# Dense head's one-hot rows: one set a slot from a bf16 number line, summed and taken a slot later, and the dense passes dealt anew

## The chip, the core and the metric

The kernel runs on one core of a Trainium2 chip, in one launch. The metric is the device time of that launch in microseconds (us); the kernel before takes 9077.14 us, the median of three runs. The core has five engines that run side by side and wait for each other through semaphores: TensorE (PE in the profile, its weight loads PEld), VectorE (DVE), ScalarE (ACT), GpSimd (POOL) and SyncE (SP, which here only starts DMAs).

## The reference

For each of 16 batches of 512 tokens by 128 features, the reference does two layers.

- A graph layer: `x = x + relu(LN(x) @ W_upd + mean over neighbours of LN(x) @ W_msg + bias)`.
- A product-key attention layer with 8 heads. For each token and head, two score vectors of 128 (one for each half of the key) give their top 16 each; the 256 sums of pairs give a final top 16 with softmax weights; the key and the value of the token are the weighted sums of 16 rows of two tables of 8 x 16384 rows. Then causal softmax attention over the 512 tokens with those keys and values, and a projection by `Wo`, summed over the heads: `x = x + ...`.

## The kernel before

**Work and stages.** A batch has 28 *slots*: 7 heads x 4 tiles of 128 tokens. In a slot, 16 indirect DMAs of GpSimd (line 396) gather the 16 table rows of each of the 128 tokens into one of three `got` buffers; TensorE sums them with their weights into `comb_ps` (line 658, the "combine"); then come the key's transpose, the scores, the softmax, the values and the projection of this tile. In the same slot VectorE ranks the scores of the next head: in the even slots of a head (t = 0, 2) it starts the ranking of two tiles, in the odd ones (t = 1, 3) it finishes them and publishes their table row numbers (`rows`, line 1129). So the rows of slots 4, 5 come at the end of slot 1, those of slots 6, 7 at the end of slot 3, and so on. GpSimd waits for two things before a slot's gathers: its `rows`, and the combine that frees its `got` buffer (`got_back`, three slots earlier, two at the places where batches meet).

**The eighth head is dense.** Its tables aren't gathered but multiplied as a whole: 128 *passes* a batch, each for two of the 128 keys. A pass is four products on VectorE (`weigh`, line 1220, `wide` from counts, ranks and ScalarE's exponentials of line 785), four transposes on TensorE (`turn`, line 505), ScalarE's copy (line 720, `wideT`) and four products with the table (`multiply`, line 519). The plan `MIDDLE` says how many passes each slot has at each of its five places (`w[0]` to `w[4]`): THREE, FOUR, FIVE, SIX are such rows of five. The last batch has its own plan, `ENDING`.

**The one-hot rows.** Before its passes, each half batch of the dense head needs four *sets*, two tiles by two sides. A set is 16 instructions on VectorE (`hit`, line 1184): the number line `iota_f` (128 numbers, fp32) compared with one of the 16 winning indices and multiplied by its weight, into `hits` (bf16). TensorE sums the 16 rows by 16 products with a bf16 identity (`add_hits`, line 495) into a corner of `comb_ps`, and VectorE takes the sum (`take_sum`, lines 1203 and 1206). The table `HITS` says in which slot: sets 0 and 1 of the second half in slot 4, sets 2 and 3 in slot 8; those of the next batch's first half in slots 24 and 26. In these slots `hit_part` puts a quarter of each set behind `w[0]`, `w[1]`, `w[2]` and `w[3]`; TensorE sums both behind `w[4]`, before the values; VectorE takes both at the slot's end. The combine of a later slot waits for the sums taken so far, as both write `comb_ps`. For the very first half (function `first`), the four sets stand ahead of batch 0, one after the other with nothing between them: hits, sum, take.

**What sets the order.** Each engine's program is written out by hand in the order of the slots; there is no scheduler. An engine that waits holds all that is behind it.

Of the kernel before, what the change touches and what calls it, by code (L numbers as in the profile page):

```python
# [10 lines left out]
P = 128  # L11
# [31 lines left out]
MIDDLE = [  # L43
    FIVE, FOUR, FOUR, THREE,
    SIX, FOUR, FIVE, THREE,
    SIX, FIVE, FIVE, FOUR,
    SIX, FIVE, FIVE, THREE,
    SIX, FOUR, FIVE, FOUR,
    SIX, FOUR, FIVE, THREE,
    SIX, FIVE, FOUR, THREE]  # L50
ENDING = [
# [14 lines left out]
PREP = {1: 0, 0: 20}  # L66
HITS = {1: {4: (0, 1), 8: (2, 3)}, 0: {24: (0, 1), 26: (2, 3)}}

# [48 lines left out]
def program(nc, x, adj, w_msg, w_upd, bias, wqpk_t, keys_t, wq, table, dense, wo, out):  # L117
# [24 lines left out]
    iota_i = sb("iota_i", [P, NKEYS], I32)  # L142
    iota_f = sb("iota_f", [P, NKEYS])

    x_in = sb("x_in", [P, T, D])
# [259 lines left out]
    def _(pe):  # L405
# [82 lines left out]

        def add_hits(b, half, g, ahead=0):

            m = b * 8 + (half * 4 + g)
            pe.wait_ge(hits_ready, m + 1)
            pe.wait_ge(sum_taken, m - ahead)
            for a in range(TOPK):
                mm = pe.matmul(sum_ps[:, g % 2, :], ident_b[:, :], hits[g % 2][:, a, :], start=(a == 0),  # L495
                               stop=(a == TOPK - 1))
            mm.then_inc(sum_ready, 1)
# [121 lines left out]
        def batch(b, first=False, last=False):  # L619
            plan = ENDING if last else MIDDLE  # L620
            k = 0
            for n in range(SLOTS):
# [22 lines left out]
                if not end:  # L645
# [3 lines left out]

                sums = 4 + len([g for m in HITS[1] if m < n for g in HITS[1][m]]) + (  # L650
                    0 if last else len([g for m in HITS[0] if m < n for g in HITS[0][m]]))
                pe.wait_ge(sum_taken, b * 8 + sums)
# [27 lines left out]
                if tile is not None:  # L680
                    if n in LEFT:
                        pe.wait_ge(sim_d_copied, b * 2 + 2)
                    key_transpose_dense(c, tile, fronts(b, n, last))
                k = passes(b, k, w[1], first)
                if t == 0:
# [12 lines left out]
                if w[4]:  # L698
                    k = passes(b, k, w[4] - 1, first)
                    lag(b, k, first)  # L700
                for g in HITS[1].get(n, ()):
                    add_hits(b, 1, g, g % 2)
                for g in () if last else HITS[0].get(n, ()):
                    add_hits(b + 1, 0, g, g % 2)
                values(slot, t)
# [232 lines left out]
    def _(dve):  # L938
# [17 lines left out]
        def setup():  # L956
            dve.wait_ge(consts, 4)
            link(dve.tensor_reduce(token_of[:, :], ident[:, :].rearrange("p (e r) -> p e r", r=TOPK), AX.X, ALU.add))
            link(dve.tensor_copy(ident_b[:, :], ident[:, :]))
            link(dve.tensor_copy(iota_f[:, :], iota_i[:, :]))  # L960
            after(link(dve.memset(spread[:, :, :, :], 0.0)))
            link(dve.tensor_reduce(upper[:, :], token_of[:, :].rearrange("p (q h) -> p h q", h=2), AX.X, ALU.add))
            for u in range(2):
                link(dve.tensor_scalar(put[:, u, 1, :], iota_f[:, 0:TOPK], -1.0, float(TOPK), ALU.mult, ALU.add))
            link(dve.tensor_copy(iota_ps, iota_i[:, 0:NCAND]))
            after(link(dve.memset(hu[:, :, D:D + 1], 1.0)))
            dve.sem_inc(ones_ready, 1)
            restart()
# [209 lines left out]
        def hit(b, half, g, part):  # L1178

            u, side = g // 2, 1 - g % 2  # L1180
            if part == 0:
                dve.wait_ge(sum_ready, past(b * 8 + half * 4 + g - 1))
            for a in range(part * 4, part * 4 + 4):
                last = dve.tensor_scalar(hits[g % 2][:, a, :], iota_f[:, :], top_f_d[:, u, side, a:a + 1],  # L1184
                                         put[:, u, side, a:a + 1], ALU.is_equal, ALU.mult)
                last = link(last) if a < TOPK - 1 else last
            if part == 3:
                last.then_inc(hits_ready, 1)
# [8 lines left out]

        def take_sum(b, half, g, upto):
            u, side = g // 2, 1 - g % 2
            dve.wait_ge(sum_ready, b * 8 + (half * 4 + upto + 1))  # L1200
            dve.sem_inc(held, 1)
# [79 lines left out]
        def first():  # L1281
# [23 lines left out]
            for g in range(4):  # L1305
                for part in range(4):
                    hit(0, 0, g, part)
                take_sum(0, 0, g, g)
            weigh(0, 0)
            restart()  # L1310

        def batch(b, first=False, last=False):
            plan = ENDING if last else MIDDLE
            k = 0
            for n in range(SLOTS):
# [7 lines left out]
                half, of_d, o = None, b, n - PREP[1]  # L1323
                if n <= max(HITS[1]):
                    half = 1
                elif n >= PREP[0] and not last:
                    half, of_d, o = 0, b + 1, n - PREP[0]

                sets = HITS[1].get(n, ()) if half == 1 else HITS[0].get(n, ()) if half == 0 else ()

                def hit_part(part):
                    for g in sets:
                        hit(of_d, half, g, part)

# [28 lines left out]
                if n == 16 and not last:  # L1363
                    norm_stats(x2)
                k = passes(b, k, w[2], last)
                negate(slot, t)
                if tile is not None:
# [31 lines left out]
                if half is not None and o == 0:  # L1399
                    rank_dense(of_d, half, 2)  # L1400
                for g in sets:
                    take_sum(of_d, half, g, sets[-1])
                final = h == GH - 1 and (last or t < 2)
# [44 lines left out]
```

## Time and profile before

| what | value |
|---|---|
| time, median of 3 runs | 9077.14 us (9075.72 to 9078.47) |
| the profiled execution's own time | 9064.73 us |
| its span, first to last instruction | 9062.7 us |
| PE busy | 7566.2 us (83%) |
| DVE busy | 7011.5 us (77%) |
| POOL busy | 6802.0 us (75%) |
| PEld busy | 5879.3 us (65%) |
| ACT busy | 4910.1 us (54%) |
| granted TensorE clock, mean | 0.928 |

The profile is of one execution, some 12 us shorter than the median of the timed runs. A busy share says how long an engine worked, not whether the end waited for it: for that the waits and the chain that ended last are read, and for a single stretch the list of instructions in order of time.

### The profile page before, as it was taken

How to read it: one execution, taken by the hardware profiler on the slowest of the kernel's cores; microseconds unless marked ns; L12 is line 12 of the kernel's file. 1: busy time of each engine (PE TensorE's matmuls, PEld its weight loads, DVE VectorE, ACT ScalarE, POOL GpSimd, SP SyncE). 2: the span in 40 equal slices, each digit the busy share in tenths (PEclk: the TensorE clock that was granted, in tenths of full speed). 3: DMA queues.
4: the chain of work that ended last, by engine and by line, in shares of the span. 5: the costliest groups of instructions: out<-in, count | busy, mean ns of one | idle time of the engine just before them, and what ended most of it. 6: DMA issues, size and time to landing. Idle time of an engine off the chain costs nothing.

```text
span 9062.7 us, 175521 instructions
## 1 busy us (share of the span) xinstructions
PE 7566.2 (83%) x49440; PEld 5879.3 (65%) x49440; DVE 7011.5 (77%) x30875; ACT 4910.1 (54%) x14163; POOL 6802.0 (75%) x7179
## 2 busy tenths in 40 slices
PE   5888888888888888888888888888888888888897
PEld 4666666666666666666666666666666666666675
DVE  7787787877878778787787877878777787777875
ACT  3555555555555555555555555565555555555564
POOL 5777777777777777777777777777777777777777
PEclk8999999999999999999999999999999999999998
DMA  4555555555555555555555555555555555555554
GB/s 137 168 172 167 166 169 170 168 167 166 173 166 172 167 166 169 171 168 171 163 173 166 174 166 166 169 171 169 171 171 164 171 167 168 172 165 169 163 180 146
DMA packets 445967, 1516.60 MB, mean 167 GB/s; under 512 B 123760, under 2 KB 141552, under 8 KB 379248
## 3 DMA queue, kind: packets, MB, share of 16 engines
q0 software_dynamic: 344064, 939.98, 33.9%
q1 hardware_dynamic: 100848, 564.37, 17.9%
q8 instruction: 440, 7.21, 0.3%
q14 instruction: 615, 5.04, 0.2%
HBM read 1499.66 MB, written 4.19 MB: 166 GB/s over the span
## 4 chain that ended last, share of the span: by engine, by line
POOL 66%; issue 22%; DVE 6%; PE 4%; DMA 1%; ACT 0%; POOLq 0%; DVEq 0%; ACTq 0%
POOL got L396 66%; DVE wide L1220 2%; DVE hits L1184 2%; PE comb_ps L658 1%; DMA got<-in_table,rows 1%; PE dense_ps L519 1%; DVE onehot L1096 0%; DVE chosen L1101 0%; PE wideT_ps L505 0%; DVE sim_rest L1032 0%; DVE onehot L1089 0%; DVE top_i L1030 0%; PE front_ps L440 0%; DVE top L1028 0%; PE comb_ps L495 0%
## 5 line engine op out<-in xcount | busy, mean ns | idle before, releaser
L396 POOL DMA_INDIRECT got<-in_table,rows x7168 | 6799.2, 949 | 2243.8 <-issue 2162.2
L519 PE MATMUL dense_ps<-tab,wideT 128*128 128x256 f32 x16384 | 4095.7, 395 | 8.5 <-ACT kv_d L720 7.0
L519 PEld LDWEIGHTS dense_ps<-tab,wideT 128*128 128x128 f32 x16384 | 3098.6, 198 | 696.0 <-issue 293.9
L1220 DVE SCALAR_TENSOR_TENSOR wide<-const_ps,rank,expo 128x128 f32<-128x128 f32 x8192 | 2300.8, 343 | 1488.1 <-PE wideT_ps L505 1172.7
L785 ACT ACTIVATE expo<-sim_d,shift 128x128 f32<-128x128 f32 x8192 | 2598.3, 392 | 154.1 <-DVE wide L1220 148.9
L720 ACT ACTIVATE wideT<-wideT_ps 128x512 f32<-128x512 f32 x2048 | 1213.4, 592 | 1084.3 <-PE wideT_ps L505 1081.6
L658 PE MATMUL comb_ps<-got,spread 128*32 128x256 f32 x14336 | 1079.5, 452 | 768.1 <-DMA got<-in_table,rows 703.5
L505 PE MATMUL wideT_ps<-ident,wide 128*128 128x128 f32 x8192 | 1262.3, 278 | 411.7 <-ACT wideT L720 391.1
L505 PEld LDWEIGHTS wideT_ps<-ident,wide 128*128 128x128 f32 x8192 | 995.2, 143 | 617.1 <-issue 432.6
L658 PEld LDWEIGHTS comb_ps<-got,spread 128*32 128x32 f32 x14336 | 515.9, 125 | 1210.8 <-issue 540.7
L720 ACT ACTIVATE kv<-comb_ps 128x256 f32<-128x256 f32 x448 | 169.5, 378 | 877.8 <-PE comb_ps L658 872.4
L1184 DVE TENSOR_SCALAR hits<-iota_f,top_f_d,put 128x128 bf16<-128x128 f32 x2048 | 558.7, 367 | 0.6 <-DVE rank L1203 0.3
L825 ACT ACTIVATE prob<-neg,neg_max 128x128 f32<-128x128 f32 x448 | 251.1, 561 | 540.9 <-DVE neg_max L1237 535.7
L1089 DVE TENSOR_TENSOR onehot<-place,const_ps 128x1600 f32<-128x1600 uint32 (+1 forms) x225 | 407.0, 1809 | 0.0
L1101 DVE TENSOR_REDUCE chosen<-onehot 128x32 f32<-128x1600 f32 (+1 forms) x225 | 405.8, 1804 | 0.0
L1096 DVE TENSOR_TENSOR onehot<-onehot,const_ps 128x1600 f32<-128x1600 f32 (+1 forms) x225 | 405.6, 1803 | 0.1
L559 PE MATMUL score_ps<-probT,kv 128*128 128x128 f32 x2240 | 338.9, 283 | 53.2 <-ACT probT L720 53.2
L559 PEld LDWEIGHTS score_ps<-probT,kv 128*128 128x128 f32 x2240 | 316.2, 195 | 89.7 <-ACT probT L720 72.0
L547 PE MATMUL score_ps<-keyT,qT 128*128 128x512 f32 (+3 forms) x896 | 356.0, 479 | 3.4 <-ACT keyT L720 2.9
L720 ACT ACTIVATE keyT<-probT_ps 128x128 f32<-128x128 f32 x448 | 119.4, 267 | 373.3 <-PE probT_ps L543 371.7
L720 ACT ACTIVATE headT<-score_ps 128x128 f32<-128x128 f32 x448 | 123.4, 275 | 352.6 <-PE score_ps L559 340.5
L1257 DVE SCALAR_TENSOR_TENSOR acc<-probT_ps,prob_inv,acc 128x128 f32<-128x128 f32 x414 | 145.3, 351 | 203.4 <-PE probT_ps L565 169.9
(168 smaller groups left out, 6915.7 us busy)
## 6 DMA issues: line engine op xcount, KB each, us to landing
tab<-in_dense SPq DMA_DIRECT2D x512, 1024.0 KB
got<-in_table,rows POOLq DMA_INDIRECT x7168, 2.7
adj_i<-in_adj SPq DMA_DIRECT2D x16, 1024.0 KB, 10.4
x_in<-in_x SPq DMA_DIRECT2D x16, 256.0 KB, 6.9
out<-fin SPq DMA_DIRECT2D x16, 256.0 KB
tab<-in_wqpk_t SPq DMA_DIRECT2D x1, 512.0 KB, 11.2
tab<-in_keys_t SPq DMA_DIRECT2D x1, 512.0 KB, 14.7
wq_sb<-in_wq SPq DMA_DIRECT2D x1, 512.0 KB, 14.4
```

The source lines that it names most:

```text
L396: pool.indirect_dma_start(out=got[got_no(n)][:, g, :], out_offset=None, in_=table, in_offset=bass.IndirectOffsetOnAxis(ap=rows[:, t * GATH ...
L505: mm = pe.transpose(wideT_ps[:, q * P:(q + 1) * P], wide[k % 2][:, q, :], ident[:, :])
L519: mm = pe.matmul(dense_ps[:, v * 2 * D:(v + 1) * 2 * D], wideT[k % 2][:, (2 * u + v) * P:(2 * u + v + 1) * P], tab[(k // CHUNK) % 2][:, (2 ...
L559: last = pe.matmul(headT_ps, kv[:, j, D:2 * D], probT[:, j * P:(j + 1) * P], start=(j == 0), stop=(j == t))
L658: mm = pe.matmul(comb_ps[j * BAND:(j + 1) * BAND, 0:2 * D], spread[:, t, j, c * BAND:(c + 1) * BAND], got[got_no(n)][:, g, :], start=(c == ...
L720: return act.activation(dst, src, ACT.Copy, scale=scale)
L785: last = act.activation(expo[k % 2][:, 2 * u + v, :], sim_d[:, 2 * half + v, 0:NKEYS], ACT.Exp, bias=shift1[:, 2 * half + v, key:key + 1])
L1089: after(link(dve.tensor_tensor(onehot[:, 0:nt, :, :].rearrange("p t k c -> p (t k) c"), place[:, t0:t0 + nt, :].rearrange("p t k -> p (t k ...
L1096: after(link(dve.tensor_tensor(hot, hot, cand[:, 0:nt, 1, :].unsqueeze(2).broadcast_to([P, nt, TOPK, NCAND]), ALU.mult)))
L1101: link(dve.tensor_reduce(chosen[:, 0:nt, 0, :], onehot[:, 0:nt, :, :], AX.X, ALU.add))
L1184: last = dve.tensor_scalar(hits[g % 2][:, a, :], iota_f[:, :], top_f_d[:, u, side, a:a + 1], put[:, u, side, a:a + 1], ALU.is_equal, ALU.mult)
L1220: last = dve.scalar_tensor_tensor(wide[k % 2][:, 2 * u + v, :], count_ps[:, v, :], rank1[:, 2 * half + v, key:key + 1], expo[k % 2][:, 2 * ...
```

## The change

Four things change.

- The number line that the hits compare is a bf16 copy, `iota_b`, made once by VectorE in its setup. The hits' output was bf16 before and still is.
- `HITS` names one set a slot: 0 to 3 of the second half in slots 4, 5, 6, 7 (before: two in 4, two in 8); those of the next batch's first half in slots 23, 24, 25, 26 (before: two in 24, two in 26).
- A set made in slot n is summed by TensorE in slot n + 1, behind the key's transpose, and taken by VectorE in slot n + 1, behind `w[2]`'s passes and before the masked scores. The `sums` that a combine waits for are counted accordingly.
- `MIDDLE` deals the 128 passes anew. By head (four slots) before: 16, 18, 20, 19, 19, 18, 18; now: 18, 17, 21, 18, 19, 17, 18. `ENDING` stays. Only two lines of the seven are shown.

The function `first` keeps its order; its hits read `iota_b` too.

```diff
 MIDDLE = [
-    FIVE, FOUR, FOUR, THREE,
-    SIX, FOUR, FIVE, THREE,
...
+    FIVE, THREE, FIVE, FIVE,
+    FIVE, THREE, SIX, THREE,
...
-HITS = {1: {4: (0, 1), 8: (2, 3)}, 0: {24: (0, 1), 26: (2, 3)}}
+HITS = {1: {4: 0, 5: 1, 6: 2, 7: 3}, 0: {23: 0, 24: 1, 25: 2, 26: 3}}
...
+    iota_b = sb("iota_b", [P, NKEYS], BF16)
...
-        def add_hits(b, half, g, ahead=0):
+        def add_hits(b, half, g):
...
-            pe.wait_ge(sum_taken, m - ahead)
+            pe.wait_ge(sum_taken, m)
...
-                sums = 4 + len([g for m in HITS[1] if m < n for g in HITS[1][m]]) + (
-                    0 if last else len([g for m in HITS[0] if m < n for g in HITS[0][m]]))
+                sums = 4 + len([m for m in HITS[1] if m + 1 < n]) + (
+                    0 if last else len([m for m in HITS[0] if m + 1 < n]))
...
+                if n - 1 in HITS[1]:
+                    add_hits(b, 1, HITS[1][n - 1])
+                if n - 1 in HITS[0] and not last:
+                    add_hits(b + 1, 0, HITS[0][n - 1])
                 k = passes(b, k, w[1], first)
...
-                for g in HITS[1].get(n, ()):
-                    add_hits(b, 1, g, g % 2)
-                for g in () if last else HITS[0].get(n, ()):
-                    add_hits(b + 1, 0, g, g % 2)
                 values(slot, t)
...
+            link(dve.tensor_copy(iota_b[:, :], iota_i[:, :]))
...
-                last = dve.tensor_scalar(hits[g % 2][:, a, :], iota_f[:, :], top_f_d[:, u, side, a:a + 1],
+                last = dve.tensor_scalar(hits[g % 2][:, a, :], iota_b[:, :], top_f_d[:, u, side, a:a + 1],
...
                 k = passes(b, k, w[2], last)
+                if n - 1 in HITS[1]:
+                    take_sum(b, 1, HITS[1][n - 1])
+                if n - 1 in HITS[0] and not last:
+                    take_sum(b + 1, 0, HITS[0][n - 1])
                 negate(slot, t)
...
-                for g in sets:
-                    take_sum(of_d, half, g, sets[-1])
```

VectorE at the end of slot 1 of batch 0, from the multiplication of the one-hot table to the publishing of the rows of slots 4 and 5, before:

```order
L1220 SCALAR_TENSOR_TENSOR wide<-const_ps,rank,expo 128x128 x4
L1096 TENSOR_TENSOR onehot<-onehot,const_ps 128x1600
L1220 SCALAR_TENSOR_TENSOR wide<-const_ps,rank,expo 128x128 x4
L1108 TENSOR_REDUCE wsum<-chosen 128x2
L1109 RECIPROCAL wsum<-wsum 128x2
L1110 TENSOR_TENSOR chosen<-chosen,wsum 128x2x16
L1101 TENSOR_REDUCE chosen<-onehot 128x2x16
L1116 STREAM_TRANSPOSE turned<-chosen 128x128
L1120 TENSOR_SCALAR half<-turned,upper 128x64
L1252 RECIPROCAL prob_inv<-prob_sum 128x1
L1257 SCALAR_TENSOR_TENSOR acc<-probT_ps,prob_inv,acc 128x128
L1129 SCALAR_TENSOR_TENSOR rows<-turned,upper,half 128x32
```

The same place now (line numbers are two higher):

```order
L1222 SCALAR_TENSOR_TENSOR wide<-const_ps,rank,expo 128x128 x4
L1098 TENSOR_TENSOR onehot<-onehot,const_ps 128x1600
L1110 TENSOR_REDUCE wsum<-chosen 128x2
L1111 RECIPROCAL wsum<-wsum 128x2
L1112 TENSOR_TENSOR chosen<-chosen,wsum 128x2x16
L1103 TENSOR_REDUCE chosen<-onehot 128x2x16
L1118 STREAM_TRANSPOSE turned<-chosen 128x128
L1122 TENSOR_SCALAR half<-turned,upper 128x64
L1254 RECIPROCAL prob_inv<-prob_sum 128x1
L1259 SCALAR_TENSOR_TENSOR acc<-probT_ps,prob_inv,acc 128x128
L1131 SCALAR_TENSOR_TENSOR rows<-turned,upper,half 128x32
```

One pass (four `wide`) between the one-hot table's product and the weights' sum is gone: slot 1 is THREE where it was FOUR. In slots 2 and 3 three passes are added.

TensorE from the probabilities of slot 4 to the scores of slot 5, before:

```order
L553 MATMUL probT_ps<-ident,prob 128x128
L519 MATMUL dense_ps<-tab,wideT 128x256 x4
L495 MATMUL comb_ps<-hits,ident_b 128x128 x32
L559 MATMUL score_ps<-probT,kv 128x128
L505 MATMUL wideT_ps<-ident,wide 128x128 x4
L565 MATMUL probT_ps<-wo_sb,headT 128x128
L486 MATMUL front_ps<-x2nT,wq_sb 128x512
L658 MATMUL comb_ps<-got,spread 32x256 x16
L519 MATMUL dense_ps<-tab,wideT 128x256 x4
L543 MATMUL probT_ps<-ident,kv 128x128
```

The same place now:

```order
L554 MATMUL probT_ps<-ident,prob 128x128
L520 MATMUL dense_ps<-tab,wideT 128x256 x4
L560 MATMUL score_ps<-probT,kv 128x128
L506 MATMUL wideT_ps<-ident,wide 128x128 x4
L566 MATMUL probT_ps<-wo_sb,headT 128x128
L487 MATMUL front_ps<-x2nT,wq_sb 128x512
L659 MATMUL comb_ps<-got,spread 32x256 x16
L520 MATMUL dense_ps<-tab,wideT 128x256 x4
L544 MATMUL probT_ps<-ident,kv 128x128
L506 MATMUL wideT_ps<-ident,wide 128x128 x4
L496 MATMUL comb_ps<-hits,ident_b 128x128 x16
```

The 32 sums that stood ahead of slot 5's combine became 16, and stand behind it and behind the key's transpose.

## Rows read from the trace of the kernel before

**Rows 1.** The page: shares of the chain that ended last, by engine.

```profile
POOL 66%; issue 22%; DVE 6%; PE 4%; DMA 1%; ACT 0%; POOLq 0%; DVEq 0%; ACTq 0%
```

**Rows 2.** POOL's waits: waited for, us in total, times, longest us.

```profile
POOL got L396 <- issue: 2162.2, 7097, 0.3
POOL got L396 <- DVE rows L1129: 55.9, 16, 41.0
POOL got L396 <- PE comb_ps L658: 25.7, 55, 9.2
```

**Rows 3.** Groups: line, engine, op, count | busy us, mean ns | idle before.

```profile
L396 POOL DMA_INDIRECT got<-in_table,rows x7168 | 6799.2, 949 | 2243.8 <-issue 2162.2
L519 PE MATMUL dense_ps<-tab,wideT 128*128 128x256 f32 x16384 | 4095.7, 395 | 8.5 <-ACT kv_d L720 7.0
L1220 DVE SCALAR_TENSOR_TENSOR wide<-const_ps,rank,expo 128x128 f32<-128x128 f32 x8192 | 2300.8, 343 | 1488.1 <-PE wideT_ps L505 1172.7
L505 PE MATMUL wideT_ps<-ident,wide 128*128 128x128 f32 x8192 | 1262.3, 278 | 411.7 <-ACT wideT L720 391.1
L1184 DVE TENSOR_SCALAR hits<-iota_f,top_f_d,put 128x128 bf16<-128x128 f32 x2048 | 558.7, 367 | 0.6 <-DVE rank L1203 0.3
```

**Rows 4.** POOL's gathers: start us, us, instruction [idle before <-releaser].

```profile
44.29 1.10 POOL L396 DMA_INDIRECT got<-in_table,rows  x1 [40.97 <-DVE rows L1129]
...
113.65 0.94 POOL L396 DMA_INDIRECT got<-in_table,rows  x1 [9.19 <-PE comb_ps L658]
...
144.07 0.94 POOL L396 DMA_INDIRECT got<-in_table,rows  x1 [10.69 <-DVE rows L1129]
...
184.21 0.95 POOL L396 DMA_INDIRECT got<-in_table,rows  x1 [0.31 <-issue]
...
9045.36 0.95 POOL L396 DMA_INDIRECT got<-in_table,rows  x1 [0.30 <-issue]
```

**Rows 5.** In `first`: first set, last sum taken; then slot 0's combine.

```profile
79.49 4.20 DVE L1184 TENSOR_SCALAR hits<-iota_f,top_f_d,put 128x128 bf16<-128x128 f32 x16
...
106.17 0.29 DVE L1206 COPY count_sb<-comb_ps 128x128 f32<-128x128 f32 x1 [2.10 <-PE comb_ps L495]
...
110.87 1.93 PE L658 MATMUL comb_ps<-got,spread 128*32 128x256 f32 x32
```

**Rows 6.** One line each: duration ns min/median/max, first and last start.

```profile
L1184 DVE TENSOR_SCALAR hits<-iota_f,top_f_d,put x2048: 321/341/602, 79.5 to 8688.9; 128x128 bf16<-128x128 f32 x187
...
L1160 DVE TENSOR_SCALAR shift<-sim_d,best_d x64: 274/280/502, 77.3 to 8555.0; 128x128 f32<-128x128 f32 x64
...
L1120 DVE TENSOR_SCALAR half<-turned,upper x225: 241/255/502, 42.8 to 8982.3; 128x64 f32<-128x64 f32 x112, 128x32 f32<-128x32 f32 x1
```

**Rows 7.** VectorE in time: setup, and slots 1 and 3 of batch 0.

```profile
3.69 0.22 DVE L960 CAST iota_f<-iota_i 128x128 f32<-128x128 int32 x1
...
138.12 1.13 DVE L1220 SCALAR_TENSOR_TENSOR wide<-const_ps,rank,expo 128x128 f32<-128x128 f32 x4
...
142.91 0.25 DVE L1129 SCALAR_TENSOR_TENSOR rows<-turned,upper,half 128x32 uint32<-128x32 f32 x1 [0.25 <-DVE acc L1257]
...
175.01 0.25 DVE L1129 SCALAR_TENSOR_TENSOR rows<-turned,upper,half 128x32 uint32<-128x32 f32 x1 [0.25 <-DVE acc L1257]
```

**Rows 8.** Middle batches: rows published, and the gather that needs them, twice.

```profile
2895.54 0.25 DVE L1129 SCALAR_TENSOR_TENSOR rows<-turned,upper,half 128x32 uint32<-128x32 f32 x1 [0.26 <-DVE acc L1257]
2911.66 0.94 POOL L396 DMA_INDIRECT got<-in_table,rows  x1 [0.30 <-issue]
...
4785.89 0.25 DVE L1129 SCALAR_TENSOR_TENSOR rows<-turned,upper,half 128x32 uint32<-128x32 f32 x1 [0.26 <-DVE acc L1257]
4796.71 0.94 POOL L396 DMA_INDIRECT got<-in_table,rows  x1 [0.30 <-issue]
```

**Rows 9.** Two gathers beside the third set of `first`.

```profile
94.57 0.98 POOL L396 DMA_INDIRECT got<-in_table,rows  x1 [0.30 <-issue]
95.85 1.04 POOL L396 DMA_INDIRECT got<-in_table,rows  x1 [0.30 <-issue]
```

More of the change, by code:

```diff
@@ L43 @@
 MIDDLE = [
-    FIVE, FOUR, FOUR, THREE,
-    SIX, FOUR, FIVE, THREE,
[L46 to L50, printed above, removed]
+    FIVE, THREE, FIVE, FIVE,
+    FIVE, THREE, SIX, THREE,
+    FIVE, FIVE, SIX, FIVE,
+    FIVE, FOUR, FOUR, FIVE,
+    FIVE, FOUR, FIVE, FIVE,
+    FIVE, FOUR, FIVE, THREE,
+    FIVE, THREE, FIVE, FIVE]
 ENDING = [
@@ L1196, in norm_dense, with take_sum @@
             dve.sem_inc(z_ready, 1)
-        def take_sum(b, half, g, upto):
+        def take_sum(b, half, g):
             u, side = g // 2, 1 - g % 2
-            dve.wait_ge(sum_ready, b * 8 + (half * 4 + upto + 1))
+            dve.wait_ge(sum_ready, b * 8 + (half * 4 + g + 1))
             dve.sem_inc(held, 1)
@@ L1307, in first @@
                     hit(0, 0, g, part)
-                take_sum(0, 0, g, g)
+                take_sum(0, 0, g)
             weigh(0, 0)
@@ L1323, in batch @@
                 half, of_d, o = None, b, n - PREP[1]
-                if n <= max(HITS[1]):
+                if o <= 3:
                     half = 1
@@ L1327, in batch @@
                     half, of_d, o = 0, b + 1, n - PREP[0]
-                sets = HITS[1].get(n, ()) if half == 1 else HITS[0].get(n, ()) if half == 0 else ()
                 def hit_part(part):
-                    for g in sets:
-                        hit(of_d, half, g, part)
+                    if n in HITS[1]:
+                        hit(b, 1, HITS[1][n], part)
+                    if n in HITS[0] and not last:
+                        hit(b + 1, 0, HITS[0][n], part)
                 tile, of = dense_tile(b, n, first, last)
@@ L1400, in batch @@
                     rank_dense(of_d, half, 2)
-                for g in sets:
-                    take_sum(of_d, half, g, sets[-1])
                 final = h == GH - 1 and (last or t < 2)
```

## The prediction

> **What bounds the kernel now.** I read the chain that ended last first, then the waits of the engine it names, then that engine's instructions in time, and only then what the change touches. The chain is GpSimd's: 66% of the span is its gathers and 22% "issue" [rows 1]. Its waits say what the 22% are: 2162.2 us in 7097 waits of 0.3 us, the gap between one gather and the next in which it waits for nobody [rows 2]. So gathers follow each other at 0.949 us [rows 3] plus 0.305 us (2162.2 / 7097), some 1.25 us, wherever nobody is late. The reader is to see that the two lines behind it hold little: `rows` from VectorE cost 55.9 us in 16 waits, of which the first, at the start, is 41.0 us; a combine on TensorE costs 25.7 us in 55, of which one is 9.2 us [rows 2]. Listed in time, the two long ones lie in batch 0: 9.19 us ahead of slot 3, 10.69 us ahead of slot 4 [rows 4]. What is left, 55.9 - 41.0 - 10.7 = 4.2 us in 14 and 25.7 - 9.2 = 16.5 us in 54 waits, is 0.3 us each, the ordinary gap. In the other 15 batches GpSimd never waits for anybody.
>
> The span can be put together from this: start 44.29, gathers 6799.2, idle time after the start 2243.8 - 41.0 = 2202.8, together 9046.3, where the last gather ends [rows 3, 4]; then 16.4 us of the last tile's combine to store. What can be won by making TensorE or VectorE faster is the two stalls, 8.9 + 10.4 = 19.3 us without the ordinary gaps, and what lies ahead of 44.29 or behind 9046.3, which the change touches by one cast. Everything else on DVE (77% busy) and PE (83%) is hidden under the gathers as long as rows and combines come in time.
>
> **The two stalls of batch 0.** Both come from `first`: the four sets run alone from 79.49 to 106.46, each 4.2 us of hits, 2.1 us until its sum is there, and the taking, and only then come the queries' products and slot 0's combine, which ends at 112.8 and lets GpSimd go on at 113.65 [rows 4, 5]. The rows for slot 4 follow from VectorE's slots 0 and 1, at 143.16, and GpSimd starts at 144.07 [rows 4, 7]. The instruction that publishes them had waited 0.25 us, and for VectorE's own work alone, so VectorE is what is late there. The total lateness of 19.3 us so moves with the time at which VectorE ends slot 1.
>
> **The change part by part.**
>
> *bf16 number line.* 64 hits lie on that path in `first`. What a hit costs with a bf16 source no row shows. One with one pointer operand takes 280 ns at 128 columns and 255 at 64 [rows 6], that is 25 ns for 64 columns, or 50 ns of a hit's 341 that depend on the columns at all. The bf16 form saves between nothing and these 50 ns; I take half, 25, as two bf16 numbers fill the bytes of one fp32 number: 64 x 25 ns = 1.6 us (0 to 3.2).
> The Trainium skill, VectorE: DVE Perf Modes, section on the perf-mode tier table, gives a `tensor_scalar` between SBUF operands 2x in fp32 and 4x in bf16; by it a hit's columns go from 67 to 33 ns, an estimate from that page, and the term is 2.1 us rather than 1.6. By its clock of 0.96 GHz a column at 1x is 1.04 ns; the rows' 25 ns for 64 columns, 0.39 ns each, agree with fp32 being past 1x already. For bf16 no row here speaks.
>
> *The plan in slots 0 and 1.* FIVE stays, FOUR becomes THREE: the `wide` of 138.12 (1.13 us) falls out ahead of the rows [rows 7]. VectorE being the one that is late, that is 1.1 us (0 if something else ends last; 2.6, one pass on TensorE, at most).
>
> *The cast of `iota_b`.* 0.22 us like its neighbour, started 0.13 us apart [rows 7]: +0.1 us ahead of the first gather (0 to 0.2).
>
> *Slots 2 and 3 of batch 0.* Three passes more before the rows of slots 6 and 7. Before, these were ready at 175.26 and needed at 184.21 [rows 4, 7]: 8.9 us to spare. One pass costs VectorE 4 x 281 ns = 1.1 us and TensorE (4095.7 + 1262.3) / 2048 = 2.6 us [rows 3]; a slot's whole pace is 16 x 1.25 = 20 us for 4.6 passes, 4.4 us each. Three cost 3.4, 7.8 or 13.2 us. Both ends of the spare time move forward together, so nothing (up to 7.8) or a stall of 4.3 us. I take nothing, as even TensorE's price, the middle one, stays under 8.9.
>
> *Hits one set a slot, in the middle batches.* As many hits, sums and takes as before. A set's sum no longer stands ahead of the next combine, so a combine can only come earlier for it. VectorE may now stand at the take in the middle of slot n + 1 if the sum is late; TensorE's sum is ahead of two groups of passes there, and VectorE's passes of `w[2]` need those, so it finds the sum done. Behind the take stand the scores and then the rows. The spare time hides what is left: the least of the 14 middle batches that I found is 4796.71 - 4786.14 = 10.6 us ahead of slot 12 [rows 8].
>
> *The passes dealt anew there.* Counted from a batch's start, the new plan is ahead by 2 passes after slots 3 and 11, behind by 3 after slot 25, and even at 27; otherwise within 1. Two passes more are 5.2 us on TensorE, 8.8 at a slot's pace. Slots 26 and 27 hold 3 passes more than before but one set less: at most 13.2 us, where slot 2's rows have 2911.66 - 2895.79 = 15.9 us [rows 8]. Slot 12's rows, with the least to spare, come behind slot 9, where both plans have made 45 passes. No cover is used up, so this costs nothing.
>
> *Gathers lengthened by hits.* Beside the four sets of `first`, four of some 20 gathers last longer, two of them 0.98 and 1.04 us, the others 0.97 [rows 9]: some 0.16 us for 64 hits, or 5 us for 2048. This may go (-5) or double (+5); I take no change.
>
> Sum for the profiled execution: 9064.7 - 1.6 - 1.1 + 0.1 = 9062.1 us. It is 12.4 us shorter than the median of the timed runs, which has the same work; so 9077.1 - 2.6 = 9074.5 us.
>
> **Rivals.**
>
> *A, neither edit of batch 0 works:* the bf16 form costs the same, and TensorE, not the pass that went, ends slot 1; perhaps slot 6 stalls up to 4.3 us. 9077 to 9081 us. For it: a hit's 341 ns are mostly not columns. Against: the stall ahead of slot 4 is put down to VectorE's rows, and these waited for VectorE alone.
>
> *B, slower, a new standstill in every middle batch:* rows of slot 12 come too late. Place: VectorE's end of slot 9, behind four slots that each make or take a set. Price: nothing until they come 10.6 us later, then each us costs up to 15 us over the batches; 12.6 us late would be 9074.5 + 2 x 14 = 9102 us. For it: slot 6 now has six passes and a set. Against: at slot 9 both plans have made the same passes and all sets.
>
> *C, slower, gathers held up by the new hits:* 558.7 us of hits lie beside some 558.7 / 1.25 = 447 gathers [rows 3]; if half of them lasted 0.09 us longer like the worst one, that is 20 us, so about 9092 us; it decides from 200 gathers on. For it: some are lengthened now. Against: few are, and the hits get shorter.
> The Trainium skill, SBUF — State Buffer, section Who interferes with whom, says that a VectorE instruction in a two-port mode and GpSimd lock each other out of a shared pair of ports for a whole instruction; by it this is the mechanism, and the fp32 hits should be under it already, with which the lengthened gathers agree.
>
> *D, both stalls go:* 9077.1 - 19.3 - 5 = 9053 us. It needs VectorE 10 us earlier in slot 1; the hits would have to lose half their time.
>
> **How the numbers follow.** Forecast 0.76, A 0.12, B 0.04, C 0.04, D 0.04. What the measurement can tell from no change is about 0.2%, 18 us. Forecast and A lie within it: same 0.88; B and C slower, 0.08; D faster, 0.04. The range: the saving's far ends are 3.2 + 2.6 + 5 = 10.8 us, so 9066, and a stall of 4.3 with 5 us of lengthened gathers gives 9087; with 2 us for the runs' own spread at the lower end, 9064 to 9087 holds a little more than 8 in 10, and leaves out B, C and D.
>
> **What would show it.** In the profile after: GpSimd's waits again two long ones, slot 3 at some 7.6 us, slot 4 at some 9.7, no third ahead of slot 6; hits at some 316 ns; gathers still 946 ns; no wait of a middle batch over 0.3 us. The forecast is wrong if GpSimd shows waits for `rows` or combines in later batches, if the mean gather leaves 949 ns by more than 3, or if the two stalls shrink by over 10 us.

## The result and the profile after

| | before | after |
|---|---|---|
| median of 15 runs, us | 9080.15 (9075.72 to 9083.85) | 9060.17 (9056.91 to 9065.27) |
| the profiled execution's own time, us | 9064.73 | 9061.93 |
| its span, us | 9062.7 | 9060.0 |

The ratio is 0.9978 [0.9971, 0.9985]: 20.0 us faster, 0.22%. The fifteen runs of before hold the three that the forecast was taken from, whose median was 9077.14 us. The forecast was 9074.5 us, its range 9064 to 9087, and most of the chance lay on no measurable difference. The time lies below the range. The two profiled executions differ by 2.8 us only, close to the 2.6 us that the prediction had worked out for them. So there are two questions: whether the steps came as priced, and where the other 17 us of the timed difference come from.

The page of after, the chain by engine, and the groups of the gathers and the hits (line, engine, operation, count | busy us, mean ns | idle before):

```profile
POOL 62%; issue 21%; PE 8%; DVE 5%; DMA 2%; ACT 1%; POOLq 0%; DVEq 0%; ACTq 0%
...
L397 POOL DMA_INDIRECT got<-in_table,rows x7168 | 6797.4, 948 | 2243.0 <-issue 2155.6
...
L1186 DVE TENSOR_SCALAR hits<-iota_b,top_f_d,put 128x128 bf16<-128x128 bf16 x2048 | 519.1, 339 | 2.8 <-DVE z_inv L1197 0.2
```

The bound is the same as in [rows 1, 3]: GpSimd's gathers and the gap between them. The gathers' busy time is 1.8 us less than in [rows 3], the hits' mean 28 ns less. GpSimd's waits (waited for, us, times, longest us) and its gathers in time (start, us, instruction, idle before):

```profile
POOL got L397 <- issue: 2155.6, 7076, 0.3
POOL got L397 <- DVE rows L1131: 60.3, 24, 43.8
POOL got L397 <- PE comb_ps L659: 27.1, 68, 6.7
```

```profile
47.12 1.10 POOL L397 DMA_INDIRECT got<-in_table,rows  x1 [43.80 <-DVE rows L1131]
...
113.78 0.95 POOL L397 DMA_INDIRECT got<-in_table,rows  x1 [6.67 <-PE comb_ps L659]
...
143.31 0.94 POOL L397 DMA_INDIRECT got<-in_table,rows  x1 [9.79 <-DVE rows L1131]
...
183.32 0.94 POOL L397 DMA_INDIRECT got<-in_table,rows  x1 [0.30 <-issue]
```

The two long waits of [rows 4] are there again, 6.67 for 9.19 us and 9.79 for 10.69 us: 3.4 us less. The rest of the two lines of waits, 60.3 - 43.8 - 9.8 = 6.7 us in 22 and 27.1 - 6.7 = 20.4 us in 67 waits, is 0.3 us each: no wait in any of the other batches. Slot 6's first gather (183.32) doesn't wait either. Put together as in the prediction, the span changed by +2.8 (first gather at 47.12 for 44.29) - 3.4 (waits) - 1.8 (gathers) = -2.4 us of the 2.7. The first gather's place varies with the same code: it stood at 44.3 to 46.9 us in the five traces of before, and at 46.5 to 47.2 in the four of after; of the change only the cast, 0.1 us, lies ahead of it. So it is luck that the 2.7 us are so close to the forecast 2.6: a late start hides about half of the 5.2 us that waits and gathers lost.

VectorE of after, batch 0 (start, us, instruction), and the hits' durations (ns, min/median/max):

```profile
82.33 3.69 DVE L1186 TENSOR_SCALAR hits<-iota_b,top_f_d,put 128x128 bf16<-128x128 bf16 x16 [0.15 <-DVE z_inv L1197]
...
106.87 0.29 DVE L1208 COPY count_sb<-comb_ps 128x128 f32<-128x128 f32 x1 [2.09 <-PE comb_ps L496]
...
179.99 0.25 DVE L1131 SCALAR_TENSOR_TENSOR rows<-turned,upper,half 128x32 uint32<-128x32 f32 x1 [0.25 <-DVE acc L1259]
```

```profile
L1186 DVE TENSOR_SCALAR hits<-iota_b,top_f_d,put x2048: 299/314/566, 82.3 to 8659.2; 128x128 bf16<-128x128 bf16 x187
```

From the first hit to the last take `first` needs 24.5 us for 26.7 in [rows 5]. A hit's median is 314 ns for 341 in [rows 6]. Slot 6's rows come at 180.24 and are needed at 183.32.

### The profile page after: what moved, and what is told of

The parts are those of the page before. It is cut to its first block, busy times and chain, and to the rows that moved or that the text cites. A ratio compares the mean times of both kernels' runs of the same rounds, so it can differ in the third digit from the quotient of the medians.

```text
span 9060.0 us, 175549 instructions
## 1 busy us (share of the span) xinstructions
PE 7538.4 (83%) x49440; PEld 5845.8 (65%) x49440; DVE 6929.1 (76%) x30876; ACT 4869.8 (54%) x14163; POOL 6800.1 (75%) x7179
## 3 DMA queue, kind: packets, MB, share of 16 engines
q1 hardware_dynamic: 100848, 564.37, 17.8%
## 4 chain that ended last, share of the span: by engine, by line
POOL 62%; issue 21%; PE 8%; DVE 5%; DMA 2%; ACT 1%; POOLq 0%; DVEq 0%; ACTq 0%
POOL got L397 62%; PE dense_ps L520 3%; DMA got<-in_table,rows 2%; PE comb_ps L659 2%; DVE wide L1222 1%; PE wideT_ps L506 1%; DVE chosen L1103 0%; PE front_ps L469 0%; DVE onehot L1098 0%; DVE onehot L1091 0%; ACT expo L786 0%; DVE hits L1186 0%; PE score_ps L560 0%; PE comb_ps L496 0%; PE score_ps L548 0%
## 5 line engine op out<-in xcount | busy, mean ns | idle before, releaser
L397 POOL DMA_INDIRECT got<-in_table,rows x7168 | 6797.4, 948 | 2243.0 <-issue 2155.6
L659 PE MATMUL comb_ps<-got,spread 128*32 128x256 f32 x14336 | 1160.9, 479 | 1071.9 <-DMA got<-in_table,rows 1022.2
L506 PE MATMUL wideT_ps<-ident,wide 128*128 128x128 f32 x8192 | 1241.8, 274 | 179.9 <-ACT wideT L721 154.8
L1186 DVE TENSOR_SCALAR hits<-iota_b,top_f_d,put 128x128 bf16<-128x128 bf16 x2048 | 519.1, 339 | 2.8 <-DVE z_inv L1197 0.2
L1239 DVE CUSTOM_DVE_ANT_0 neg<-score_ps,mask 128x128 f32<-128x128 f32 x448 | 217.5, 485 | 98.9 <-PE score_ps L548 51.9
L721 ACT ACTIVATE probT<-probT_ps 128x128 f32<-128x128 f32 x448 | 194.1, 433 | 177.5 <-PE probT_ps L554 174.1
```

The source lines that it names most:

```text
L397: pool.indirect_dma_start(out=got[got_no(n)][:, g, :], out_offset=None, in_=table, in_offset=bass.IndirectOffsetOnAxis(ap=rows[:, t * GATH ...
L506: mm = pe.transpose(wideT_ps[:, q * P:(q + 1) * P], wide[k % 2][:, q, :], ident[:, :])
L659: mm = pe.matmul(comb_ps[j * BAND:(j + 1) * BAND, 0:2 * D], spread[:, t, j, c * BAND:(c + 1) * BAND], got[got_no(n)][:, g, :], start=(c == ...
L721: return act.activation(dst, src, ACT.Copy, scale=scale)
L1186: last = dve.tensor_scalar(hits[g % 2][:, a, :], iota_b[:, :], top_f_d[:, u, side, a:a + 1], put[:, u, side, a:a + 1], ALU.is_equal, ALU.mult)
```

## The experiments

Times are compared within one job, where all kernels share a chip and the runs of the kernel before.

### First job: which part gives what

Before, once more:

> The kernel before, unchanged, profiled and timed once more. The two profiles so far differ by 2.7 us in span, the timed medians by 20 us. Theory 1 (batch 0 alone): the change moves nothing but batch 0's stalls, and the profiled execution of before was a short one among many: ratio 1.000, the new profile's span 9062 to 9080 us, and if it is near 9078 its extra time lies in gathers or gaps of all batches alike, with no wait of GpSimd in a middle batch. Theory 2 (gathers): the fp32 hits lengthen gathers more in most executions than in the one profiled: mean gather over 950 ns, the longer ones beside hits. Theory 3 (late slots): in most executions of before GpSimd waits for combines or rows in middle batches, some 1 us a batch.

9068.93 us against 9069.47, 1.0 [0.9991, 1.0009]. The same kernel that the record has at 9080 ran at 9069 on this chip.

Before, with the bf16 number line alone:

```diff
+    iota_b = sb("iota_b", [P, NKEYS], BF16)
...
+            link(dve.tensor_copy(iota_b[:, :], iota_i[:, :]))
...
-                last = dve.tensor_scalar(hits[g % 2][:, a, :], iota_f[:, :], ...
+                last = dve.tensor_scalar(hits[g % 2][:, a, :], iota_b[:, :], ...
```

> The kernel before with the bf16 number line alone; sets and plan as before. Theory 1: 64 hits shorter by 28 ns (339 against 367 ns mean) on batch 0's path, less 0.1 us for the cast: -1 to -3 us, ratio 0.9998. Theory 2: most of the 20 us, ratio 0.998 to 0.9985. Theory 3: little, -1 to -3 us, ratio 0.9998.

9058.82 us, 0.9990 [0.9981, 0.9999], 10.7 us less. The gathers of e1, by duration (ns, min/median/max), and those of this kernel as a group:

```profile
L396 POOL DMA_INDIRECT got<-in_table,rows x7168: 942/946/1444, 46.5 to 9052.3; - x200
```

```profile
L397 POOL DMA_INDIRECT got<-in_table,rows x7168 | 6795.8, 948 | 2241.1 <-issue 2165.7 <-DVE rows L1131 55.2 <-PE comb_ps L659 20.2
```

The gathers were busy 6804.5 us in e1 and 6795.8 us here: 8.7 us of the 10.7. The stalls lost 2.2 us (e1 8.4 + 10.4, here 6.2 + 10.4, without the ordinary 0.3 us). Laid over each other, 679 gathers in e1 ran beside a hit, and their start-to-start time was 14.5 ns longer than the usual 1251 ns; here it was 659 gathers and 1.4 ns. That is 9.8 us against 0.9: the 8.9 between them is, within 0.2 us, what the gathers lost. So batch 0 alone (theory 1) is not enough, and theory 2 has the right mechanism, with less than half of its 20 us.

After, with the fp32 number line (so the sets' new places and the new plan), and the same with the old plan (the sets' new places alone):

```diff
-    iota_b = sb("iota_b", [P, NKEYS], BF16)
...
-            link(dve.tensor_copy(iota_b[:, :], iota_i[:, :]))
...
-                last = dve.tensor_scalar(hits[g % 2][:, a, :], iota_b[:, :], ...
+                last = dve.tensor_scalar(hits[g % 2][:, a, :], iota_f[:, :], ...
```

> The changed kernel with the fp32 number line: one set a slot, sums a slot later and the new plan, no bf16. Theory 1: -1 us, ratio 0.9999. Theory 2: no gain beyond 1 us, ratio 0.9999. Theory 3: most of the 20 us, ratio 0.998 to 0.9985.

> One set a slot, summed and taken a slot later, with the fp32 line and the plan of before: no pass moves. Theory 1: 0, ratio 1.000. Theory 2: 0, ratio 1.000. Theory 3: some of the 20 us if it is the two sets in a slot that are late, none if it is the passes: a ratio between 0.998 and 1.000 that with the third run splits the gain between sets and plan.

9064.88 us, 0.9996 [0.9987, 1.0005], and 9062.55 us, 0.9993 [0.9984, 1.0002]: 4.6 and 6.9 us less. Their gathers took 6798.3 and 6797.4 us, 6 to 7 less than e1's; stalls 8.6 + 9.5 and 8.4 + 10.4. So the parts don't add up: -10.7 for the line and -6.9 for the places, while the whole of them gave some 9.5 on other chips (below; after itself was not run in this job). What shortens the gathers when only the places change isn't settled: the gathers beside hits were 10.0 and 8.2 ns longer there, over 935 and 912 of them, which accounts for 0.5 and 2.4 of the 6 to 7 us. The rest lies in gathers beside no hit, and their surplus over the median gather differs as much between traces of before alone: 13.5 us in e1, 8.7 to 11.3 in the three others with the same median, 8.9 and 9.3 here. No part alone gives 20 us, and the whole of this job lies within the 0.2%.

### Second job: hits doubled, and before against after

Before and after once more; then two kernels in which each hit is issued twice, the second time into a buffer that nobody reads: after with the fp32 line (e7), and after as it is (e8).

```diff
+    idle = sb("idle", [P, TOPK, NKEYS], BF16)
...
+                link(dve.tensor_scalar(idle[:, a, :], iota_b[:, :], top_f_d[:, u, side, a:a + 1],
+                                       put[:, u, side, a:a + 1], ALU.is_equal, ALU.mult))
```

> The kernel before, unchanged, beside the changed one on one chip, so that their traces can be compared. Theory 2 (hits hold up gathers): the busy time of the gathers is 6799 to 6815 us, as many us over 6797 as the run is slower than 9062, start and stalls put aside. Theory 1 (batch 0 alone): the gathers' busy time is that of the changed kernel within 2 us.

> The changed kernel again, beside the kernel before. Theory 1: ratio 0.9997 (-3 us). Theory 2: -3 us of batch 0 and -6 to -17 us of shorter gathers, ratio 0.998 to 0.999; gathers' busy time 6794 to 6798 us.

> One set a slot and the new plan with the fp32 line (the third run), and every hit issued twice, the second time into a buffer that nobody reads. Batch 0 grows by 64 x 0.27 = 17 us in both theories, in its stalls. Theory 1: the gathers' busy time stays at 6798 us, 17 us slower in all. Theory 2: the gathers' busy time grows by as much again as the fp32 hits lengthen them now, 5 to 10 us, 22 to 27 us slower than the third run.

> The changed kernel with every hit issued twice in the same way, bf16 line. Batch 0 grows by 64 x 0.24 = 15 us in both theories. Theory 1: the gathers' busy time stays. Theory 2, if bf16 hits hold up fewer gathers: the gathers' busy time grows by 1 to 4 us, less than half of what the fp32 hits add.

Before 9065.75 us (1.0); after 9056.81 us, 0.9989 [0.9980, 0.9998], 9.3 us less. But the profiled executions of these two took 9083.47 and 9077.26 us, 18 and 20 us more than the median of the timed runs of the same kernels. Their gathers, as a group (busy us, mean ns) and by duration (ns, min/median/max), first e5, then e6:

```profile
L396 POOL DMA_INDIRECT got<-in_table,rows x7168 | 6814.6, 951 | 2247.3 <-issue 2165.6 <-DVE rows L1129 57.9 <-PE comb_ps L658 23.8
```

```profile
L396 POOL DMA_INDIRECT got<-in_table,rows x7168: 942/949/1449, 46.9 to 9064.3; - x200
```

```profile
L397 POOL DMA_INDIRECT got<-in_table,rows x7168 | 6809.2, 950 | 2246.6 <-issue 2161.5 <-DVE rows L1131 59.2 <-PE comb_ps L659 25.9
```

```profile
L397 POOL DMA_INDIRECT got<-in_table,rows x7168: 941/949/1237, 46.5 to 9058.2; - x200
```

The median gather is 949 ns in both, for 946 in the traces of the first job. 3 ns times 7168 would be 21.5 us; the gathers' busy time itself is 13.7 us above the mean of the other traces of before (6800.9 us), and 14.0 above that of after (6795.2). The idle time before them is within 4 us of [rows 3]. So an execution has a level, set by how long the ordinary gather takes, that either kernel can be at. The other ten executions of e5 took 9064 to 9068 us, those of e6 9053 to 9060; that they were at 946 ns is read from their times, as only the profiled execution has a trace.

Doubled, the fp32 hits gave 9124.02 us, 1.0065 [1.0051, 1.0078]; the bf16 hits 9075.30 us, 1.0009 [1.0000, 1.0018]. Both traces have the 946 ns level, and the gathers differ by 9.5 us (e7, then e8):

```profile
L397 POOL DMA_INDIRECT got<-in_table,rows x7168 | 6804.1, 949 | 2294.3 <-issue 2160.2 <-DVE rows L1130 95.6 <-PE comb_ps L659 38.5
```

```profile
L398 POOL DMA_INDIRECT got<-in_table,rows x7168 | 6794.6, 948 | 2254.9 <-issue 2162.9 <-DVE rows L1132 59.6 <-PE comb_ps L660 32.4
```

e8 has 2048 hits more than after, and its gathers are not longer than after's 6797.4: a bf16 hit costs the gathers nothing that shows, an fp32 hit does. As traces of one kernel differ by up to 5.3 us in this sum (before, 6799.2 to 6804.5), the single gathers say it better. A gather that overlaps an fp32 hit lasts on average 11.1 to 15.7 ns longer than its trace's median in the five traces of before, and 9.0 to 10.4 ns in e3, e4 and e7. One that overlaps a bf16 hit lasts 1.5 to 3.3 ns longer in all eight traces that have them, e8 with its doubled hits among them; one beside no hit 0.7 to 2.2 ns in all of these traces.

The greater part of e7's loss is something else, the idle time. Its slot 3 waits 25.4 us, and in 13 batches GpSimd now waits for slot 10's rows, 33 us in all beyond the ordinary gap, for instance

```profile
286.37 0.94 POOL L397 DMA_INDIRECT got<-in_table,rows  x1 [4.75 <-DVE rows L1130]
...
4230.90 0.94 POOL L397 DMA_INDIRECT got<-in_table,rows  x1 [3.34 <-DVE rows L1130]
```

That is rival B's mechanism, two slots earlier, and it needed 521 us more of busy time on VectorE to appear (7517.3 us for e3's 6996.3). In after and in e8 the middle batches show no such wait, nor does any trace of before: the theory that late rows of the middle batches cost the timed runs something falls.

### Third job: which kernel has which level

Before and after again, after with the old plan, and after with `first` overlapped: set g - 1's sum is taken behind set g's hits instead of ahead of them.

```diff
-                take_sum(0, 0, g)
+                if g:
+                    take_sum(0, 0, g - 1)
+            take_sum(0, 0, 3)
```

> The kernel before on another occasion. Two traces so far (of before and of the changed kernel) have nearly every gather at 949 ns instead of 946, which over 7168 gathers is 20 us. Theory L (a level of the whole execution, whatever the kernel): both levels turn up for either kernel, and at equal level the two kernels differ by 9 to 11 us. Theory K (the change decides the level): the kernel before is at 949 in most executions, some 9080 us, the changed one at 946.

> The changed kernel beside it. Theory L: ratio 0.9988 to 0.9991 (-8 to -11 us) once more, and in the trace the same median gather as the other kernel's or a difference of 3 ns that the time shows too. Theory K: ratio 0.9975 to 0.998.

> The changed kernel with the plan of before: bf16 line and one set a slot, no pass moved. If the new plan is worth only the pass taken out of slot 1 of batch 0: 1 us slower than the changed kernel, ratio to before 0.9990 to 0.9992. If the plan costs or gains in middle batches: over 3 us either way, with waits of GpSimd there.

> The changed kernel, and in the work ahead of batch 0 a set's sum is taken after the next set's hits, not before them, so that VectorE makes hits while TensorE sums. Three waits of 2.1 us go, 0.4 us comes back at the end. If batch 0's stalls are set by the hits: the stalls of slots 3 and 4 together shrink by 5 to 6 us, as does the time against the changed kernel. If something else in batch 0 takes over (rows of slot 6): less.

| | timed median, us | profiled, us | its median gather | gathers, us |
|---|---|---|---|---|
| e9, before | 9085.04 | 9066.96 | 946 ns | 6800.3 |
| e10, after | 9076.25, 0.9990 [0.9981, 0.9999] | 9058.58 | 946 ns | 6794.0 |
| e11, old plan | 9076.94, 0.9989 [0.9980, 0.9998] | 9080.83 | 949 ns | 6811.0 |
| e12, `first` overlapped | 9067.91, 0.9980 [0.9971, 0.9989] | 9068.54 | 949 ns | 6811.5 |

Here it is the other way round: the profiled executions of e9 and e10 are at the 946 ns level and 18 us shorter than the timed ones. Both kernels moved together, so the theory that the new kernel always runs at the lower level falls, and the one that the level belongs to the execution and not to the code stands. At equal level, e9 to e10: the first gather 46.2 to 47.2 (+1.0), gathers -6.3, the two waits 8.54 + 10.76 to 6.72 + 9.80 (-2.8): -8.1 us, and the spans differ by 8.2.

The plan's own part is the step from e11 to e10: 0.7 us less. In the first job the same step, e4 to e3, was 2.3 us more, so the timed runs don't show that the plan gains anything. e12 gains 8.3 us over after, where 5 to 6 were expected; its waits ahead of slots 3 and 4 are 6.8 us shorter than e10's, and where the other 1.5 us come from isn't shown. The wait ahead of slot 3 is gone from its list of long waits, which has one row left:

```profile
134.46 0.95 POOL L397 DMA_INDIRECT got<-in_table,rows  x1 [9.45 <-DVE rows L1131]
```

and VectorE (same view as above) is through with `first` 18.1 us after its first hit, for 24.8 in after:

```profile
80.10 7.37 DVE L1186 TENSOR_SCALAR hits<-iota_b,top_f_d,put 128x128 bf16<-128x128 bf16 x32
...
97.90 0.29 DVE L1208 COPY count_sb<-comb_ps 128x128 f32<-128x128 f32 x1 [2.22 <-PE comb_ps L496]
```

e12 is faster than both kernels on that chip: 17.8 us ahead of before, and that with a profiled execution at 949 ns.

### Fourth job: what in a hit holds a gather up

Before, with each hit as the two-tensor form, the weight broadcast as a second tensor; and before and after a last time.

```diff
-                last = dve.tensor_scalar(hits[g % 2][:, a, :], iota_f[:, :], top_f_d[:, u, side, a:a + 1],
-                                         put[:, u, side, a:a + 1], ALU.is_equal, ALU.mult)
+                last = dve.scalar_tensor_tensor(hits[g % 2][:, a, :], iota_f[:, :], top_f_d[:, u, side, a:a + 1],
+                                                put[:, u, side, a:a + 1].broadcast_to([P, NKEYS]),
+                                                ALU.is_equal, ALU.mult)
```

> The kernel before, each hit written as an instruction with two tensor inputs (the fp32 line and the weight spread over the columns) in place of one tensor and two pointers; nothing else. Theory P (what holds up gathers is the mode in which a one-tensor instruction takes two columns a cycle): hits get longer, 340 to 420 ns, and yet the gathers' busy time falls to that of the bf16 run, 6795 to 6797 us where the median gather is 946 ns, 4 to 6 us less than before; batch 0's stalls grow by 0 to 5 us; ratio 0.9995 to 1.000. Theory S (gathers are held up in proportion to the time VectorE spends on hits, whatever the mode): the gathers' busy time stays at 6799 to 6806 us or grows with the hits, ratio 1.000 to 1.001.

> The kernel before on one more occasion, for the level of the gathers. Theory L: 9062 to 9072 us where the median gather is 946 ns, 9080 to 9090 where it is 949.

> The changed kernel beside it. Theory L: -8 to -11 us at whichever level, ratio 0.9988 to 0.9991. Theory K (the change itself decides the level): -20 us on a chip where the kernel before is at 9080, ratio 0.9978.

Before 9066.92 us, 1.0 [0.9992, 1.0009]; after 9056.00 us, 0.9990 [0.9981, 0.9999], 9.6 us less; gathers 6799.4 and 6794.3 us, both at 946 ns. The two-tensor form took 9201.62 us, 1.0148 [1.0135, 1.0161]. Its gathers as a group, and one run of hits in time with the gather beside it:

```profile
L396 POOL DMA_INDIRECT got<-in_table,rows x7168 | 6937.2, 968 | 2242.0 <-issue 2168.8 <-DVE rows L1129 56.7 <-PE comb_ps L658 16.5
```

```profile
1323.54 2.19 DVE L1184 SCALAR_TENSOR_TENSOR hits<-iota_f,top_f_d,put 128x128 bf16<-128x128 f32 x8
1323.61 2.93 POOL L396 DMA_INDIRECT got<-in_table,rows  x1 [0.30 <-issue]
```

The idle time is that of [rows 3]; against e14 the gathers take 137.8 us more and the launch 134.7. The gather shown starts 0.07 us behind the run's start and ends 0.81 us behind its end. Not every gather is held like this: of the 402 that start inside a run of hits, 125 last over 1.5 us, each ending some 0.82 us behind the run, and they make up 121 of the 138 us. Of the 137 that a run finds already started none lasts over 0.96 us. What decides among the 402 stays open. The hits are no longer than before (mean 343 ns for 367), so their duration doesn't foretell this. Neither theory of the text above had such a loss, and both fall. What counts here is the form of the instruction.

The Trainium skill, SBUF — State Buffer, section Who interferes with whom, says that a VectorE instruction with two SBUF inputs contends with a GpSimd instruction that reads SBUF; the 2.93 us agree. The same section counts `tensor_scalar` in a two-port mode among what contends, and a bf16 one can be in such a mode; by e8's 6794.6 us with 4096 hits the bf16 hits of this kernel don't hold its gathers up, and the measurement decides.

## Why the prediction missed

**The hits in `first`, right.** Forecast 25 ns a hit, 1.6 us (0 to 3.2). From the first hit to the last take `first` became 2.1 us shorter, 33 ns a hit; a set of hits went from 4.20 to 3.69 us. The Trainium skill, VectorE: DVE Perf Modes, section on the perf-mode tier table, gave 2.1 us as an estimate from that page; the trace agrees.

**The pass taken out of slot 1, right in size.** Forecast 1.1 us. The wait ahead of slot 4 is 10.66 to 10.76 us in eight traces with the old plan and 9.79 or 9.80 us in six with the new one: 0.9 us. Forecast and measured waits: 7.6 and 6.67, 9.7 and 9.79. Two traces stand apart, e6 (new plan, 7.90 and 11.48 us) and e11 (old plan, 7.98 and 12.47 us), but between these two the pass is worth 1.0 us as well. What they share shows in the stretches of batch 0, in TensorE (window, us, busy us by engine, granted clock, DMA share, GB/s; after, then e6, then e11):

```profile
80.00:106.00 26.00, 6.83 (x60) 6.04 (x61) 17.48 (x80) 2.67 (x9) 19.76 (x21) 0.50 0.36 106
106.00:115.00 9.00, 7.72 (x59) 4.99 (x57) 5.40 (x25) 4.69 (x11) 1.89 (x2) 0.88 0.10 29
115.00:125.00 10.00, 9.30 (x67) 7.71 (x71) 9.74 (x58) 8.57 (x28) 7.57 (x8) 1.00 0.38 108
```

```profile
110.10:117.00 6.90, 4.92 (x48) 2.79 (x47) 3.10 (x20) 5.04 (x15) 2.04 (x3) 0.99 0.07 20
117.00:120.40 3.40, 3.40 (x10) 2.77 (x11) 2.85 (x15) 1.83 (x7) 2.69 (x3) 0.50 0.42 116
120.40:125.00 4.60, 4.60 (x27) 4.09 (x26) 3.55 (x22) 3.25 (x10) 3.48 (x4) 1.00 0.39 102
```

```profile
117.60:121.00 3.40, 3.40 (x10) 2.77 (x10) 2.76 (x14) 1.74 (x7) 2.62 (x3) 0.50 0.44 121
```

Through `first` TensorE is busy for 6.8 of 26 us and has half its clock, the level of 1.2 GHz. Right behind it the clock goes to full, 2.4 GHz. In after it stays there through slots 0 and 1 (granted 1.00 up to 145 us). In e6 it rose at 110.1 us, and after a stretch with 4.9 us of work in 6.9 it was at half once more from 117.0 to 120.4; e11 has the same dip from 117.6 to 121.0. That slots 0 and 1 pass through this rise, and in some executions a dip, was seen by no term of the prediction. That the dip is what lengthens the waits is argued from two traces and not shown; e3 has one from 138.7 to 142.1 us, and its wait stayed at 9.79.

**The cast, right:** `spread`'s memset behind it in the setup moved from 4.39 to 4.53 us, 0.14 for 0.1.

**Slots 2 and 3, right, though with less to spare than thought.** Of 8.9 us 3.1 were left [rows 7]: the three passes used 5.8 us, between VectorE's 3.4 and TensorE's 7.8, and no stall came.

**The middle batches, right:** no wait above 0.3 us. The least that I found to spare there is 10.6 us, slot 6's rows against their gather, for the 10.6 of [rows 8]:

```profile
2417.39 0.25 DVE L1131 SCALAR_TENSOR_TENSOR rows<-turned,upper,half 128x32 uint32<-128x32 f32 x1 [0.33 <-DVE acc L1259]
2428.22 0.94 POOL L397 DMA_INDIRECT got<-in_table,rows  x1 [0.30 <-issue]
```

The prediction's count of the passes has one slip: after slot 26 too the new plan is behind, by 2. Nothing hung on it.

**"Gathers lengthened by hits ... I take no change", wrong.** The term had been bounded at -5 and +5, and it came at the lower of the two. The gathers' busy time at the 946 ns level is 6799.2, 6804.5, 6800.3 and 6799.4 us in four traces of before, mean 6800.9, and 6797.4, 6794.0 and 6794.3 in three of after, mean 6795.2: 5.6 us less. At the 949 ns level it is 6814.6 to 6809.2, 5.4 less. e2 shows that the bf16 form alone brings it, and the gathers that overlap a hit (11.1 to 15.7 ns longer beside fp32, 1.5 to 3.3 beside bf16) that it is the fp32 form that costs. [rows 9] had shown the effect, and its size, 5 us, came out right; what failed is the choice of the middle between two signs. With it the saving would have been 2.6 + 5 = 7.6 us rather than 2.6.

**"12.4 us shorter than the median ... which has the same work", wrong.** This is the step that put the time out of the range. It carried the profile's distance to the median over to the changed kernel as a constant. That distance is no constant, and it has changed sides: the profiled execution is 18 us above the timed median in e5 and 18 us below in e9, of the same kernel, and it goes with the level of the gathers as far as traces exist (949 ns in e5, 946 in e9). After's record shows no distance at all: 9061.93 profiled, 9060.17 timed. Without the step the forecast would have been the 9062.1 us of the sum; measured were 9060.17. That they lie so close is partly luck, as the sum left out the gathers' 5.6 us.

Beside each other in one job, before and after differ by 9.3 to 9.6 us: three jobs on three chips agree on that, 0.10%, within what a measurement of this kernel tells from no change. So of the recorded 20 us some 10 were not repeated in any of them. That the runs of before on the record were mostly at the higher level, those of after at the lower, would explain them in kind, and after's trace, at 946 ns, agrees; but no trace of those runs of before exists, and the full step between the levels, 18 to 20 us in time, on top of the 9.5 would be too much. This is argued and not shown.

**The rivals.** A falls: both edits of batch 0 worked, if not in each execution. B appeared only in e7, with the hits doubled. C had the mechanism (hits do hold gathers up) and the wrong sign, since the new form holds up fewer; e13 shows how large C can be with another form. D did not come: the two stalls stayed, and e12 shows that for one of them the order of take and hits in `first` had to change, not the hit's price.

## What to carry to other kernels

Where GpSimd's gathers set the pace, an edit on VectorE is priced by two things that its own busy time doesn't show: what its instruction form does to the length of the gathers beside it, and what it does to the first batch's chain, the only place where gathers wait here in before and after. Before a profile's distance to the timed median is taken along into a forecast, look at the median of the instruction that bounds the kernel: a few ns times thousands of them can be a level that the next execution doesn't have. And a sum that is taken right after it is made costs its latency each time; taking it one set later gave 8.3 us here, nearly as much as the whole change.

## What the hardware showed that was not expected

- The ordinary gather has at least two levels, 946 and 949 ns in the median, constant over an execution. In the traces this is 14 us of the gathers' busy time; profiled and timed executions of one kernel lie 18 to 20 us apart with it. On one chip the first execution and the later ones differ in it (e5: 9083.47 profiled, 9065.75 timed), on another the other way (e9: 9066.96 and 9085.04). What sets the level stays open.
- A run of eight hits with two tensor inputs can hold a gather that starts inside it until the run is over (2.93 us for 0.94); 125 gathers were held so, none that had started before its run. Over the kernel this cost some 135 us, while the hits themselves got no slower.
- Beside an fp32 hit a gather lasted on average 9 to 16 ns longer than the median one, 7 to 10 us in all for 2048 hits; beside a bf16 hit 1.5 to 3.3 ns, beside none 0.7 to 2.2. Why the sets' new places with fp32 hits also shortened the gathers by 6 to 7 us on one chip stays open.
